# Attention's weighted values summed with tokens on partitions, tile by tile

## What was changed

Values and ones of two heads now stand side by side in `v_pair` (16 + 2 columns). For each tile the transposed probabilities are the stationary operand and `v_pair` the moving one, so that numerators and denominators come out with tokens on partitions. VectorE takes the reciprocal of 128x16, multiplies 128x128, TensorE transposes the divided heads (128x128), and ScalarE copies them for the projection, which goes tile by tile. The order of the tail, the PSUM banks and the semaphores follow from that. Apart from this, the first four experts' casts are on GpSimd, and GpSimd's order of the last experts and the LayerNorm powers is changed.

```diff
@@ -118,10 +118,11 @@
         kT = sb("kT", [D, NB, KEYS])
         k_blk = sb("k_blk", [D, NB, HH, KEYS])
         v_in = sb("v_in", [P, NB, D])
-        v_blk = sb("v_blk", [P, NB, Q, 2, 4 * HD])
+        v_pair = sb("v_pair", [P, NB, PAIRS, 2 * HD + 2])
         row_max = sb("row_max", [P, 2, H])
-        rden = sb("rden", [D, 2, TOK])
-        headsT = sb("headsT", [D, NB, TOK])
+        rden = sb("rden", [P, 2, H])
+        heads_sb = sb("heads_sb", [P, 2, D])
+        headsT = sb("headsT", [D, NT, P])

         x2, x1T = xn, xnT
         ones = sb("ones", [D, P])
...
@@ -243,8 +246,12 @@
         def f32(tile_ap):
             return tile_ap.bitcast(F32)

-        def pv_bank(b):
-            return PV_BANK if b < NB - 1 else LAST_PV_BANK
+        def pv_bank(j):
+            return LATE_PV_BANK.get(j, PV_BANK)
+
+        def weighted(j):
+
+            return banks[:, pv_bank(j), 0:PV_COLS].rearrange("p (m n) -> p m n", m=PAIRS)

         def proj_bank(g):
             return PROJ_BANK if g < NG - 1 else LAST_PROJ_BANK
...
@@ -334,17 +341,20 @@

             def value_block(b):

-                src = v_in[:, b].rearrange("k (q u n) -> k q u n", q=Q, u=2)
-                for u in range(2):
-                    pool.tensor_tensor(v_blk[:, b, :, u, u * 2 * HD:(u + 1) * 2 * HD], src[:, :, u],
-                                       pair_mask[:].unsqueeze(1).to_broadcast([P, Q, 2 * HD]), ALU.mult).then_inc(vblk_ready, 1)
-
-            def lo_weights(e, parts=1):
-                pool.wait_ge(w_hi_ready, e + 1)
-                for n in range(parts):
-                    some = slice(n * ROW // parts, (n + 1) * ROW // parts)
-                    ins = pool.tensor_tensor(w[:, e, 1, some], w_raw[:, e, 1, some], f32(w[:, e, 0, some]), ALU.subtract)
-                ins.then_inc(w_lo_ready, 1)
+                pool.tensor_tensor(v_pair[:, b, :, 0:2 * HD], v_in[:, b].rearrange("k (m n) -> k m n", m=PAIRS),
+                                   pair_mask[:].unsqueeze(1).to_broadcast([P, PAIRS, 2 * HD]), ALU.mult).then_inc(vblk_ready, 1)
+
+            def cast_weights(e):
+                pool.wait_ge(w_loaded[e // PER_LOAD], 16)
+                pool.wait_ge(w_tail_loaded[e // PER_LOAD], 16)
+                pool.tensor_copy(w[:, e, 0], w_raw[:, e, 1]).then_inc(w_hi_cast, 1)
+
+            def lo_weights(e):
+                if e < POOL_CASTS:
+                    pool.wait_ge(w_hi_cast, e + 1)
+                else:
+                    pool.wait_ge(w_hi_ready, e - POOL_CASTS + 1)
+                pool.tensor_tensor(w[:, e, 1], w_raw[:, e, 1], f32(w[:, e, 0]), ALU.subtract).then_inc(w_lo_ready, 1)

             ln_rstd(0)
             pool.wait_ge(half_ready, 1)
...
@@ -352,7 +362,6 @@
             key_block(0)
             ln_rstd(1)
             ln_rstd(2)
-            pool.wait_ge(blk_cleared, 1)
             pool.wait_ge(v_copied, 1)
             for b in range(NB):
                 if b > 0:
...
@@ -370,17 +379,17 @@
             pool.tensor_copy(lanes_b[:], iota_s[:]).then_inc(lanes_ready, 1)
             pool.wait_ge(below_set, 1)
             pool.tensor_copy(below_b[:], below[:]).then_inc(below_ready, 1)
-            for e in range(E - 2):
+            for e in range(E):
+                if e < POOL_CASTS:
+                    cast_weights(e)
                 lo_weights(e)

             def ln2_rstd(g):
                 pool.wait_ge(var2_ready, g + 1)
                 pool.tensor_tensor(rstd[:, of_group(g)], var_eps[:, of_group(g)], minus_half[:], ALU.pow).then_inc(rstd2_ready, 1)

-            ln2_rstd(0)
-            for e in range(E - 2, E):
-                lo_weights(e, 2)
-            ln2_rstd(1)
+            for g in range(NG):
+                ln2_rstd(g)

             def gather(b):
                 if b >= GATHERED:
...
@@ -434,10 +443,14 @@
                 for n in range(PT_PARTS):
                     m = PT_PARTS * j + n
                     act.wait_ge(pT_done, m + 1)
-                    if t == 0 and n == 0 and b >= 2:
-                        act.wait_ge(pv_done, b - 1)
+                    if n == 0 and j >= 2 * T:
+                        act.wait_ge(pv_done, j - 2 * T + 1)
                     act.copy(probsT[:, b % 2, n * PER_BANK:(n + 1) * PER_BANK, t * P:(t + 1) * P],
                              banks[:, PT_BANK + m % PT_BANKS].rearrange("p (j n) -> p j n", n=P)).then_inc(pT_copied, 1)
+
+            def headsT_copy(j):
+                act.wait_ge(headsT_done, j + 1)
+                act.copy(headsT[:, j], banks[:, pv_bank(j), HEADST_AT:]).then_inc(headsT_copied, 1)

             def hi_weights(e):
                 act.wait_ge(w_pads_cleared, 1)
...
@@ -458,12 +471,14 @@
             for j in range(NT + PT_LAG - 1):
                 if j < NT:
                     exps(j)
+                if j >= PT_LAG + 1:
+                    headsT_copy(j - PT_LAG - 1)
                 if j == 0:
                     queries_copy(2)
                 if j >= PT_LAG - 1:
                     probsT_copy(j - PT_LAG + 1)
-                if 1 <= j <= E - 2:
-                    hi_weights(j - 1)
+                if 1 <= j <= E - POOL_CASTS:
+                    hi_weights(POOL_CASTS + j - 1)

             def x1T_copy(g):
                 act.wait_ge(x1T_done, g + 1)
...
@@ -482,8 +497,8 @@
                 act.activation(tanh_gap[:, 1, of_group(g)], gap[:, of_group(g)], ACT.Tanh, scale=-0.5).then_inc(tanh_ready, 1)

             x1T_copy(0)
-            for e in range(E - 2, E):
-                hi_weights(e)
+            for j in range(NT - 2, NT):
+                headsT_copy(j)
             act.activation(table_scrap[:], tanh_g[:], ACT.Silu)
             ln2(0)
             tanh_of_gap(0)
...
@@ -526,8 +541,6 @@
             for e in range(E):
                 ins = dve.memset(iota_e[:, e:e + 1], float(e))
             ins.then_inc(consts_ready, 1)
-            dve.memset(v_blk[:], 0.0).then_inc(blk_cleared, 1)
-            dve.memset(ones_blk[:], 0.0).then_inc(blk_cleared, 1)
             dve.memset(h[:, :, FF:FP], 0.0)
             dve.memset(xg[0:1, 0], 0.0)
             dve.memset(restart[:], 1.0).then_inc(pads_cleared, 1)
...
@@ -584,15 +597,20 @@
                 dve.tensor_tensor(probs[:, j % PROB_SLOTS], scores, row_max[:, j % 2].unsqueeze(2).to_broadcast([P, H, KEYS]),
                                   ALU.subtract).then_inc(scores_shifted, 1)

-            def heads(b):
-
-                dve.wait_ge(pv_done, b + 1)
-                dve.reciprocal(rden[:, b % 2], banks[:, pv_bank(b), TOK:2 * TOK]).then_inc(rden_ready, 1)
-                dve.wait_ge(rden_ready, b + 1)
-                dve.tensor_tensor(headsT[:, b], banks[:, pv_bank(b), 0:TOK], rden[:, b % 2], ALU.mult).then_inc(heads_ready, 1)
+            def heads(j):
+
+                dve.wait_ge(pv_done, j + 1)
+                if j >= 2:
+                    dve.wait_ge(headsT_done, j - 1)
+                dve.reciprocal(rden[:, j % 2].rearrange("p (m u) -> p m u", u=2), weighted(j)[:, :, 2 * HD:]).then_inc(rden_ready, 1)
+                dve.wait_ge(rden_ready, j + 1)
+                dve.tensor_tensor(heads_sb[:, j % 2].rearrange("p (m u n) -> p m u n", m=PAIRS, u=2),
+                                  weighted(j)[:, :, 0:2 * HD].rearrange("p m (u n) -> p m u n", u=2),
+                                  rden[:, j % 2].rearrange("p (m u) -> p m u", u=2).unsqueeze(3).to_broadcast([P, PAIRS, 2, HD]),
+                                  ALU.mult).then_inc(heads_ready, 1)

             def residual(g):
-                dve.wait_ge(proj_done, g + 1)
+                dve.wait_ge(proj_done, GT * (g + 1))
                 dve.wait_ge(tanh_g_ready, 1)
                 dve.scalar_tensor_tensor(x1[:, g].rearrange("p t d -> p (t d)"), banks[:, proj_bank(g)], tanh_g[:, 0:1],
                                          x1[:, g].rearrange("p t d -> p (t d)"), ALU.mult, ALU.add).then_inc(x1_ready, 1)
...
@@ -752,11 +770,10 @@

             ln1_moments(0)

-            dve.wait_ge(blk_cleared, 2)
             dve.wait_ge(mask_ready, 2)
             dve.tensor_reduce(half_mask[:], head_mask[:].rearrange("p (s h) -> p h s", s=HALVES), AX.X, ALU.max).then_inc(half_ready, 1)
-            for u in range(2):
-                dve.tensor_copy(ones_blk[:, u, u * 2 * HD:(u + 1) * 2 * HD], pair_mask[:]).then_inc(ones_ready, 1)
+            dve.tensor_copy(v_pair[:, :, :, 2 * HD:].rearrange("p b m u -> p (b m) u"),
+                            pair_mask[:].rearrange("p (u n) -> p u n", u=2)[:, :, 0].unsqueeze(1).to_broadcast([P, NB * PAIRS, 2])).then_inc(ones_ready, 1)
             ln1(0)
             ln1_moments(1)
             ln1_moments(2)
...
@@ -766,18 +783,18 @@
             dve.tensor_scalar(half_g[:, 0:1], tanh_g[:, 1:2], 0.5, None, ALU.mult).then_inc(half_g_ready, 1)
             for j in range(NT):
                 shift(j)
-                b, odd = divmod(j - PT_LAG - T, T)
-                if b >= 0 and odd == 0:
-                    heads(b)
```

(107 more changed lines are left out.)

## The program it belongs to

```python
Q = (x @ Wq.T).reshape(B, xN, 16, 8)
KV = (z @ Wkv.T).reshape(B, zN, 2, 16, 8)
K, V = KV[:, :, 0], KV[:, :, 1]
attn = softmax(einsum('bqhd,bkhd->bhqk', Q, K) * SCALE, axis=-1)
O = einsum('bhqk,bkhd->bqhd', attn, V).reshape(B, xN, 128)
x = x + tanh(g_xattn) * (O @ Wo.T)
```

## Baseline

| what | us |
|---|---|
| median of 3 runs (lowest, highest) | 137.84 (137.78, 137.95) |
| the profiled execution: its time, its span | 135.66, 133.8 |
| busy: TensorE, VectorE, GpSimd, ScalarE | 102.3, 100.1, 80.2, 62.7 |
| busy from 30 to 35: TensorE, VectorE, ScalarE, GpSimd | 4.24, 4.93, 4.56, 3.73 |
| one VectorE pass over a tile's 128x1024 scores: maximum, subtraction | 1.22, 1.22 |
| one reciprocal of 128x256, one multiplication of 128x256 | 1.76, 0.42 |
| mean granted clock of TensorE from 20 to 45, from 50 to 55 | 1.00, 0.50 |

### Its profile

The page is one execution under the profiler, slowest core; times in us unless marked ns, Lnnn a source line. Parts: engine busy times, 40 slices in busy tenths (PEclk is TensorE's granted clock), DMA queues, the critical chain, the costliest instruction groups (busy, mean ns, idle before and its releaser), DMA issues.

```text
span 133.8 us, 2447 instructions
## 1 busy us (share of the span) xinstructions
PE 102.3 (76%) x745; PEld 83.5 (62%) x745; DVE 100.1 (75%) x291; ACT 62.7 (47%) x127; POOL 80.2 (60%) x95
## 2 busy tenths in 40 slices
PE   4986996989796349971389999999999999962000
PEld 5733434547474238551359899999999999952000
DVE  6779999999697997999522688788787887761063
ACT  3132798989898425000013555555655556520000
POOL 7299828686839820000687777877878777786000
PEclk9999999999999955599555999999999999999655
DMA  3899940000000040500022221211221131110294
GB/s 112 205 350 350 357 158 7 0 0 0 5 0 2 25 132 0 157 2 0 25 61 50 48 59 44 54 46 39 51 38 44 44 46 49 39 42 15 78 275 118
DMA packets 10878, 10.46 MB, mean 78 GB/s; under 512 B 1902, under 2 KB 9203, under 8 KB 10866
## 3 DMA queue, kind: packets, MB, share of 16 engines
q1 hardware_dynamic: 8146, 7.09, 17.1%
q0 software_dynamic: 1472, 2.56, 7.9%
q10 hardware_dynamic: 1248, 0.66, 1.7%
HBM read 7.68 MB, written 3.08 MB: 80 GB/s over the span
## 4 chain that ended last, share of the span: by engine, by line
PE 42%; DVE 20%; ACT 12%; POOL 9%; issue 8%; DMA 7%; ACTq 1%; POOLq 0%; DVEq 0%
ACT probsT L439 6%; PE banks L928 6%; POOL y_rows L392 5%; PE banks L1063 5%; PE banks L1065 5%; PE banks L1064 5%; PE banks L1072 5%; PE banks L1084 4%; PE banks L1086 3%; DMA y_pairs<-y_rows 3%; PE banks L854 3%; DMA xg<-x_rows,rows 3%; PE banks L1048 2%; DVE in_lane L683 2%; ACT w L446 2%
## 5 line engine op out<-in xcount | busy, mean ns | idle before, releaser
L388 POOL DMA_INDIRECT xg<-x_rows,rows x23 | 22.3, 972 | 20.4 <-DVE rows L728 13.7
L392 POOL DMA_INDIRECT y_rows<-y,rows x23 | 23.0, 1000 | 7.6 <-issue 6.0
L346 POOL TENSOR_TENSOR w<-w_raw,w 128x1088 fp32r<-128x1088 f32 (+1 forms) x10 | 20.2, 2036 | 6.8 <-ACT w L446 6.8
L813 DVE SCALAR_TENSOR_TENSOR h<-silu,share,banks 128x352 f32<-128x352 f32 x23 | 13.3, 580 | 7.5 <-ACT silu L500 4.5
L1063 PE MATMUL banks<-w,xg_hi 128*128 x46 | 17.6, 382 | 0.2 <-DVE xg_lo L808 0.2
L818 DVE TENSOR_TENSOR h_lo<-banks,h_hi 128x384 fp32r<-128x384 f32 x23 | 12.8, 558 | 5.3 <-ACT h_hi L504 5.3
L496 ACT CAST xg_hi<-banks 128x128 fp32r<-128x128 f32 x23 | 6.1, 265 | 22.3 <-PE banks L1048 22.3
L1065 PE MATMUL banks<-w,xg_lo 128*128 x46 | 15.7, 340 | 0.0
L504 ACT CAST h_hi<-banks 128x384 fp32r<-128x384 f32 x23 | 11.0, 479 | 9.7 <-PE banks L1072 9.7
L1064 PE MATMUL banks<-w,xg_hi 128*128 x46 | 15.5, 338 | 0.0
L1084 PE MATMUL banks<-w,h_hi 128*128 x69 | 14.0, 311 | 0.6 <-DVE y L825 0.6
(11 more groups left out here) (149 smaller groups left out, 218.3 us busy)
## 6 DMA issues: line engine op xcount, KB each, us to landing
w_raw<-experts_w SPq DMA_DIRECT2D x4, 960.0 KB, 8.6
x_rows<-xn SPq DMA_DIRECT2D x4, 256.0 KB, 2.6
y_pairs<-y_rows SPq DMA_DIRECT2D x4, 128.0 KB, 3.2
y_pairs<-y_rows ACTq DMA_DIRECT2D x4, 128.0 KB, 3.7
out<-x SPq DMA_DIRECT2D x4, 128.0 KB, 1.8
w_raw<-experts_tail SPq DMA_DIRECT2D x4, 96.0 KB, 8.7
xg<-x_rows,rows POOLq DMA_INDIRECT x23, 2.6
y_rows<-y,rows POOLq DMA_INDIRECT x23, 2.3
```

Source lines behind the costliest of these rows:

```text
L346: ins = pool.tensor_tensor(w[:, e, 1, some], w_raw[:, e, 1, some], f32(w[:, e, 0, some]), ALU.subtract)
L388: pool.indirect_dma_start(xg[:, b % GATHERED], None, x2_rows, bass.IndirectOffsetOnAxis(rows[:, b:b + 1], 0)).then_inc(gathered[b % GATHER ...
L392: pool.indirect_dma_start(y_rows, bass.IndirectOffsetOnAxis(rows[:, b:b + 1], 0), y[:, b % SCATTERED], None, bounds_check=PAIRS_ALL - 1, o ...
L813: dve.scalar_tensor_tensor(h[:, b % 2, 0:FF], silu[:, b % 2], share[:, b:b + 1], banks[:, GU_BANK + 2 * (b % 2) + 1, 0:FF], ALU.mult, ALU. ...
```

## Measured

Change in run time: +12.2%.

The kernel became slower: 153.36 us median (151.61 to 154.56, 4 runs) against 137.81 us (135.87 to 137.95); the ratio is 1.1223, 95% interval 1.1147 to 1.1299. The profiled execution took 151.61 us and spans 149.8 us; that of before 135.66 and 133.8 us, so their spans differ by 16.0 us where the medians differ by 15.5.

The account below looks back on a forecast made before the run. With ScalarE, VectorE and TensorE nearly full in attention, TensorE's 5 us plus some 2 us in the tail and ScalarE's 3 to 5 us delay the second residual 10 to 11 us; less 1.5 us: 146.5 us, range 141.5 to 150.5.

Parts of the forecast that it names:

- The direction: Whole kernel: slower, chance 0.88, at 146.5 us, as TensorE gets more work in attention where engines are nearly full.
- the 1.5 us to be given back at the end: Behind the second residual: about 1.5 us returned, with TensorE at full instead of half clock.
- The price of a narrow pass: TensorE's values and denominators: a stationary load sets 0.13 us a pass, sixteen passes a tile cost 2.1 us.
- The rival in which such passes flow at 0.05 us: Attention: narrow products at 0.05 us a pass, about 2.9 us a tile, kernel 134 us; chance of faster 0.09.
- A tile of 4.4 us: Attention: TensorE needs 4.4 us a tile with the head transpose; 5 us over five tiles from tile 3.
- The late copy on ScalarE: Attention: transposed heads' copy waits behind an exponential and, in four tiles, a cast; 3 to 5 us in all.
- The step that failed: the clock: Attention's narrow passes priced from the router's at full clock, 0.13 us each; no loss from a falling clock was named.
- The credit: Behind the second residual: about 1.5 us given back, where TensorE would be at full instead of half clock.
- The second residual came 15.9 us later (62.88 against 47.03 us), not 10 to 11: End of attention and its tail: the second residual, at 47.03 us before, was to come 10 to 11 us later.
- The casts on GpSimd cost nothing: GpSimd: the four moved weight casts end before their users and cost nothing.

## Afterwards

### Why the prediction was wrong

The main cause, stated outright: the new form gives TensorE nearly twice the time for values and denominators, in sixteen passes a tile that each load 128 stationary columns and move only 18, and with that work the granted clock falls to half for much of the attention. Halving the number of those passes brought the changed kernel from 153.4 to 140.9 us, 12.5 of the 15.5 us. A part of that is the passes' own time and a part is the clock: with the same number of passes but 128 moving columns the kernel took 146.4 us, so about 7 us of the loss went with the half clock. (That is by medians; the two profiled executions differ by 3.9 us.) The passes are this dear only in the new order of the work: 64 useless ones added to the kernel before cost it 2.2 us.

**The direction, right.** The prediction said slower, since TensorE gets more work where no engine has room. The measured loss was 15.5 us where 8.7 were forecast, and 153.36 us lies above the range of 141.5 to 150.5. With the clock held up by 128 moving columns the kernel took 146.4 us, next to the forecast of 146.5. That is in part luck: the start of the third scores 3.0 us late was in no term, and the 1.5 us to be given back at the end did not come.

**The price of a narrow pass, nearly right.** It was taken as 0.13 us, from the router's products, because the stationary load and not the moving columns sets it. Measured at full clock: 1.77 us for sixteen where 2.1 were forecast, 0.11 us each. The rival in which such passes flow at 0.05 us did not come true.

**A tile of 4.4 us, right in size and only half right in its reason.** At full clock a tile took 4.47 us with 18 columns (23.40 to 27.87 us once ScalarE's copy was put earlier) and 4.46 us with 128. The prediction put this down to TensorE's passes. With half of the passes, wide columns and the early copy it was still 4.47 us. There a ring holds it: the old tile's division stands behind the new tile's subtraction in VectorE's queue, and its transpose ahead of the next scores in TensorE's. Opening that ring alone brought the tile to 3.70 us and that kernel from 139.4 to 137.4 us. With all passes TensorE's own work is about as long as the ring (it waited 0.22 us of a tile's 4.46), an estimate by which neither fewer passes nor an open ring would gain much alone in the steady tiles; the open ring was not run with all passes. The small cost of the 64 useless passes in the kernel before fits this: in its order no transpose of divided heads stands between two tiles' scores.

**The late copy on ScalarE, right in mechanism, its price in time uncertain.** The prediction said that the copy of the transposed heads stands behind an exponential and a weight cast, 0.4 to 1.5 us a tile, 3 to 5 us in all. In the changed kernel three pauses of 0.87, 0.61 and 0.87 us can be seen, 2.35 us in all, two of them ended by that copy; with the clock held up by wide products they were 0.92, 1.67, 1.64 and 0.65 us, 4.9 in all. Taking them away shortened the attention by 4.7 us between the profiled executions, the slowest of four against the fastest, but the medians by only 1.7 us (146.4 to 144.7). With 18 columns the median stayed (153.5 us), with executions from 147.3 to 157.9 us.

**The step that failed: the clock.** Every term was priced at full clock, and 1.5 us were even credited behind the residual, "where TensorE would be at full instead of half clock". Before, the granted clock was 0.99 from the third scores to the second residual; after, it was 0.79, and the same sixteen passes took 3.10 and 3.60 us in place of 1.93. The credit did not come: from the second residual to the end the two kernels took 86.8 and 86.9 us, and the clock was 0.50 in both over the 5 us that begin 3 us behind it. The second residual came 15.9 us later (62.88 against 47.03 us), not 10 to 11; 3.0 us of that lie ahead of the third scores.

**Why the clock fell.** The first explanation, the pauses, does not suffice: with the copy put earlier TensorE was busy for 13.39 of 14.2 us and the clock fell right behind that (0.55 over 3.8 us); after 13.3 us back at full it stood at half for 12.8 us while the engine was busy for 12.44. With 128 moving columns instead of 18 and otherwise the same queues, the clock was 1.00 over the whole attention, and the medians are 144.7 and 153.5 us. Without the early copy the same exchange gave 146.4 and 153.4 us and a clock of 0.96 in place of 0.79, with longer pauses than before. So the small number of moving columns was what brought the clock down here. It need not be all: in the kernel with wide products and the late copy the clock still fell once, for 3.4 us, behind a pause of 0.92 us, and without the pauses it did not. The Trainium skill, "TensorE: Matmul & The Clock Gate", section "What's actually happening", says that the gate goes by how busy TensorE has recently been. The runs agree only if "busy" is not read as the busy time of the profile: there TensorE stood at 94% before the fall, with stationary loads under way for 9.40 of the 14.2 us. Seven filler transposes of 128 columns ahead of four tiles' values helped in the same way (148.9 us, clock 0.92).

**The casts on GpSimd cost nothing, right.** The kernel before with these casts moved took 136.0 us, ratio 0.9938 (0.9884 to 0.9993).

**What the numbers do not settle.** The third tile's scores began 3.0 us later in the profiled execution. Some of this belongs to no change: the kernel before with only the casts moved began them at 16.86 us in its profiled execution, ahead of its first cast on GpSimd at 18.04 us, and with 64 added passes at 14.79 us. In the changed kernel TensorE waited 2.22 us for VectorE's normalised tiles where the kernel before waited 1.23 us, and the next scores took 2.08 us in place of 1.13. The wait has a visible origin: GpSimd now writes each batch's values in one instruction of 0.46 us where there were two, so its second key block (1.04 us from 11.52 us) runs beside VectorE's last normalisation. VectorE's four normalisations took 2.88 us in place of 1.90; before, only one ran beside a key block and took 1.08 us, against 0.35 us for one that did not. No run isolated this. The parts also don't add up as single numbers. Clock, passes, ring and late copy overlap, and the order in which they are taken away decides what each seems to be worth.

### What to carry to other kernels

When a product is turned round so that the large operand becomes stationary, price it by the stationary loads, and ask what the clock will do with work that loads much and moves little: here 128 moving columns in place of 18 cost 7% more time a pass at full clock, and the median fell by 7 us. When a result goes from TensorE to VectorE and back within a tile, follow the ring through both queues; a step placed ahead of the next tile's first one can make the two engines take turns, and here work taken off TensorE then gained nothing in a tile (4.47 us with eight passes as with sixteen). Read a stretch's granted clock beside its busy share, and price the terms at both levels where the kind of instruction changes.

### What the runs showed of the hardware

Sixteen passes with 128 stationary columns took 1.77 us start to start when they moved 18 columns (34.01 to 35.78 us) and 1.89 us when they moved 128 (33.70 to 35.59 us), both at full clock: seven times the columns for 7% more time.

With 18 moving columns and ScalarE's copy early, the granted clock fell from 1.00 to half behind 14.2 us in which TensorE was busy for 94%. It came back within 3.8 us, with the same kind of work. Later it stood at 0.51 for 12.8 us at 97% busy, where the work was mostly passes of 18 and 8 moving columns. In the same order of work with 128 columns it stayed at 1.00. Narrow passes alone don't do it: 64 of 18 columns, mixed with the products of 256 columns of the kernel before, left it at 1.00 over 35.1 us.

With the narrow passes the time also scattered, four executions each: the kernel with ScalarE's copy earlier lay between 147.3 and 157.9 us, with a mean clock of 0.78 to 0.86, and its counterpart with 128 columns between 143.9 and 145.5 us with 0.88 to 0.89.

VectorE's normalisation of a 128x128 tile took 1.08 us beside a GpSimd multiplication of 128x512 and 0.35 us otherwise, in the kernel before.
